# A four-layer graph network: attributes turned first, output products released bank by bank, and one multiply moved from GpSimd to VectorE

## The edit

- `turn` and `turned`: in layers 1 and 2 the attributes are turned and copied first, not last. The next load of attribute rows waits for the vectors' turn.
- Layer 3: a second DMA puts the 64 attribute columns into `XG[..., 0:64]`, beside the node's scalars. One turn of 128 columns and one copy handle both; the hidden product reads rows 0 to 63 and the scalar product rows 64 to 127.
- `outputs`, all layers: bank q waits for the copy of sum q alone, where all four waited for the fourth copy.
- Layers 1 to 3: the multiply of vectors and direction goes from GpSimd to VectorE (`dot_products`).

```diff
-    for L, (...) in enumerate(((128, 32, 0, 160), (128, 64, 64, 96), (128, 10, 100, 64), (64, 64, 64, 96))):
+    for L, (...) in enumerate(((128, 32, 0, 160), (128, 64, 64, 96), (128, 10, 100, 64), (128, 64, 64, 96))):
...
-        HSK = (128, 128, 128, 64)
+        HSK = (128, 128, 128, 128)
...
-                        on(sp, "p_at", L, i - 1, u)
+                        on(sp, "p_xtv", L, i - 1, u)
                 sp.dma_start(A[:, u, :, :], rows[i * 2 + u]).then_inc(row_ready[u], 16)
+                if L == 3:
+                    sp.dma_start(XG[:, u, :, 0:S], rows[i * 2 + u][:, :, A64:A64 + S]).then_inc(row_ready[u], 16)
...
-                    pool.wait_ge(row_ready[u], i * 16 + 16 * (HALF * L + 1))
+                    loads = 16 if L < 3 else 32
+                    pool.wait_ge(row_ready[u], i * loads + 16 * HALF * L + loads)
...
-                before(pool, "d_dt", L, i, u)
-                dot(XG[:, u, :, 2 * S:2 * S + V3], DOT[:, :, 0:V3], i, u, "d_er", "l_dot")
                 if L in L12:
+                    on(pool, "d_er", L, i, u)
                     pool.tensor_tensor(XG[:, u, :, 0:S], XG[:, u, :, S:2 * S], ...
...
             def turn(i, u):
                 ...
+                if L < 3:
+                    before(pe, "d_p1", L, i, u)
+                    flip(F[2], k_at, lambda q: A[:, u, q, ATC[L]:ATC[L] + k_at], "p_at")
                 before(pe, "d_p3", L, i, u)
-                flip(F[0], HSK[L], (lambda q: xs[:, q, 0:P]) if L < 3 else (lambda q: xs[:, q, S:2 * S]), "p_xts")
+                flip(F[0], P, lambda q: xs[:, q, 0:P], "p_xts")
                 before(pe, "d_p5" if L != 2 else "a_v", L, i, u)
                 flip(F[1], P, lambda q: xs[:, q, 2 * S:2 * S + P], "p_xtv")
-                before(pe, "d_p1", L, i, u)
-                flip(F[2], k_at, lambda q: A[:, u, q, ATC[L]:ATC[L] + k_at], "p_at")
...
             def scalars(i, u):
                 if L:
-                    on(pe, "a_at", L, i, u)
+                    on(pe, "a_at" if L < 3 else "a_xts", L, i, u)
                     ...
-                    product(F[3], "p_hid", W(f"fc{L}"), AT[0:k_at, u, :])
+                    product(F[3], "p_hid", W(f"fc{L}"), (AT if L < 3 else XTs)[0:k_at, u, :])
                 on(pe, "a_xts", L, i, u)
-                product(F[0], "p_hs", W(f"hs{L}"), XTs[0:HSK[L], u, :])
+                k_hs = 0 if L < 3 else S
+                product(F[0], "p_hs", W(f"hs{L}", r0=k_hs), XTs[k_hs:P, u, :])
...
             def outputs(i, u):
-                before(pe, "a_sum", L, i, u, per=Q)
                 on(pe, "d_p1", L, i, u)
                 for q in range(Q):
                     e = slice(q * P, (q + 1) * P)
+                    wait(pe, sems["a_sum"], i * (2 * Q) + (base("a_sum", L) * Q + u * Q + q + 1 - Q))
                     pe.matmul(O[:, q, 0:sw + V], P1[:, u, e], W(f"oab{L}"), ...)
...
             def turned(i, u):
-                move(XTs[0:HSK[L], u, :], F[0][0:HSK[L], :], "a_xts", "p_xts", i, u)
+                if L < 3:
+                    move(AT[0:ATR[L], u, :], F[2][0:ATR[L], :], "a_at", "p_at", i, u)
+                move(XTs[:, u, :], F[0][:, :], "a_xts", "p_xts", i, u)
                 move(XTv[:, u, :], F[1][:, :], "a_xtv", "p_xtv", i, u)
-                move(AT[0:ATR[L], u, :], F[2][0:ATR[L], :], "a_at", "p_at", i, u)
...
+            def dot_products(i, u):
+                before(dve, "d_dt", L, i, u)
+                on(dve, "d_er", L, i, u)
+                dve.tensor_tensor(xd(DOT[:, :, 0:V3]), xd(XG[:, u, :, 2 * S:2 * S + V3]), bd(ER[:, u, :, 0:3]), ALU.mult).then_inc(sems["d_dm"], 1)
...
             def dot(i, u):
-                on(dve, "l_dot", L, i, u)
+                on(dve, "d_dm", L, i, u)
...
                 if more:
                     cross_products(j, v)
+                if more2:
+                    dot_products(i + 1, u)
+                if more:
                     selectors(j, v)
                 if more2:
                     dot(i + 1, u)
```

More of the change, by code:

```diff
@@ L75, in put @@
         at += cols
-    for L, (hs, at_rows, hid, sw) in enumerate(((128, 32, 0, 160), (128, 64, 64, 96), (128, 10, 100, 64), (64, 64, 64, 96))):
+    for L, (hs, at_rows, hid, sw) in enumerate(((128, 32, 0, 160), (128, 64, 64, 96), (128, 10, 100, 64), (128, 64, 64, 96))):
         put(f"hs{L}", hs, P)
@@ L298, in events @@
                 sem(name)
-        events(ALL, "p_xts", "p_xtv", "p_at", "p_hs", "p_hv", "p_wab", "p_w3", "p_out", "p_sum",
-               "a_xts", "a_xtv", "a_at", "a_s2", "a_v", "a_sum", "d_p1", "d_p3", "d_car", "d_er",
-               "d_tb1", "d_v1", "l_dot", "d_dt")
+        events((0, 1, 2), "p_at", "a_at")
+        events(ALL, "p_xts", "p_xtv", "p_hs", "p_hv", "p_wab", "p_w3", "p_out", "p_sum",
+               "a_xts", "a_xtv", "a_s2", "a_v", "a_sum", "d_p1", "d_p3", "d_car", "d_er",
+               "d_tb1", "d_v1", "d_dt")
+        events(ZERO, "l_dot")
+        events(CONV, "d_dm")
         events(CONV, "p_hid", "a_hid", "a_msg_s", "d_kc")
@@ L777, in edge_sync @@
                     else:
-                        on(sp, "p_at", L - 1, HALF - 1, v)
+                        on(sp, "p_xtv", L - 1, HALF - 1, v)
             loop(sp, HALF, load)
@@ L1531, in edge_vector @@
                     direction(0, u)
+                    dot_products(0, u)
                     dot(0, u)
@@ L1905, in conv @@
         if L == 3:
-            put("hs3", 0, 0, ls, c_h)
-            put("hs3", 0, S, ls, c_h)
+            put("hs3", S, 0, ls, c_h)
+            put("hs3", S, S, ls, c_h)
         else:
```

## What the kernel has to compute

```python
rhat = edge_attr / norm(edge_attr)            # E x 3
w = relu(edge_feature @ W_fc1) @ W_fc2        # E x 64 -> 64 -> 224
w0, w1, w2, w3, w4 = split(w, [64, 128, 160, 192])
xs, xv = (s @ W_nl0)[dst], (v @ W_nl1)[dst]   # scalars, vectors at one end
out0a = w0 * xs
out0b = w3 * einsum('emi,ei->em', xv, sh1)    # vector . direction
out1a = (w1 * xs)[:, :, None] * sh1[:, None, :]
out1b = w2[:, :, None] * xv
out1c = w4[:, :, None] * cross(xv, sh1)
agg = segment_sum(concat(...), src)           # per node
out_s, out_v = agg_s @ W_out_s + skip_s, agg_v @ W_out_v + skip_v
```

## The kernel as it stood

| | before |
|---|---|
| time, median of 3 | 6414.39 us |
| the profiled execution's own time | 6392.14 us |
| span of the profile | 6390.2 us |
| TensorE products (PE) busy | 4682.8 us, 73% |
| TensorE weight loads (PEld) busy | 3581.3 us, 56% |
| VectorE (DVE) busy | 4290.7 us, 67% |
| ScalarE (ACT) busy | 2683.8 us, 42% |
| GpSimd (POOL) busy | 4424.7 us, 69% |
| mean granted TensorE clock | 0.867 of full speed |
| chain that ended last | PE 38%, POOL 22%, issue 15%, DMA 8%, ACT 7%, DVE 5% |

### Its profile

One profiled execution on the slowest core, in us unless ns is written; L12 is line 12 of the kernel. 1 busy time (PEld: TensorE's weight loads), 2 busy tenths in 40 slices (PEclk: granted clock), 3 DMA queues, 4 the chain that ended last, 5 costly groups with the idle time before them and its releaser, 6 DMA issues.

```text
span 6390.2 us, 104434 instructions
## 1 busy us (share of the span) xinstructions
PE 4682.8 (73%) x25280; PEld 3581.3 (56%) x25280; DVE 4290.7 (67%) x12296; ACT 2683.8 (42%) x6452; POOL 4424.7 (69%) x6661
## 2 busy tenths in 40 slices
PE   7788557777777775007998877688887769999776
PEld 3577445555555554004555577555557745555676
DVE  8888557777777775555666599644437855555688
ACT  0355323333333332443333367533336743333577
POOL 1477467777767774886666588777767867777588
PEclk9999878888888877558999988899988989999888
DMA  9544511111111112982222278522228832222587
GB/s 419 190 110 110 70 34 38 36 34 36 36 37 34 35 36 76 281 272 62 58 59 56 65 245 266 157 64 64 62 73 259 270 109 56 58 55 56 175 268 227
DMA packets 636449, 742.45 MB, mean 116 GB/s; under 512 B 245749, under 2 KB 479443, under 8 KB 629704
## 3 DMA queue, kind: packets, MB, share of 16 engines
q1 hardware_dynamic: 537160, 576.31, 29.9%
q0 software_dynamic: 99200, 165.16, 9.8%
HBM read 447.67 MB, written 311.60 MB: 119 GB/s over the span
## 4 chain that ended last, share of the span: by engine, by line
PE 38%; POOL 22%; issue 15%; DMA 8%; ACT 7%; DVE 5%; SPq 4%; POOLq 1%; DVEq 0%; ACTq 0%
PE ps_f L920 13%; POOL sb_RS L1735 5%; PE ps_o L997 4%; PE ps_o L991 4%; PE ps_o L980 3%; PE ps_o L976 3%; SPq L440 3%; POOL sb_XG L794 2%; PE ps_o L985 2%; DMA sb_GN<-agg_dst 2%; DMA sb_XD<-x_in,sb_A 2%; POOL sb_RST L838 2%; POOL sb_RS L1733 2%; POOL sb_XD L798 2%; ACT sb_M L1172 2%
## 5 line engine op out<-in xcount | busy, mean ns | idle before, releaser
L1688 ACT ACTIVATE sb_XI<-sb_XI,sb_NM,sb_RS 128x160 f32<-128x160 f32 x1600 | 701.6, 509 | 351.9 <-POOL sb_NM L1737 350.8
L1172 ACT COPY sb_M<-ps_o 128x192 f32<-128x192 f32 (+2 forms) x800 | 245.6, 307 | 910.5 <-PE ps_o L997 904.4
L991 PEld LDWEIGHTS ps_o<-sb_MSG,sb_SEL 128*128 128x128 f32 x1600 | 322.0, 224 | 502.4 <-issue 502.4
L991 PE MATMUL ps_o<-sb_MSG,sb_SEL 128*128 128x192 f32 (+2 forms) x1600 | 457.6, 373 | 169.5 <-issue 152.9
L1310 DVE TENSOR_TENSOR sb_P<-ps_f,sb_S 128x512 f32<-128x512 f32 x200 | 138.0, 690 | 560.4 <-PE ps_f L920 560.4
L885 POOL DMA_INDIRECT agg_dst<-sb_M,sb_IDX x400 | 406.7, 1017 | 151.7 <-issue 132.1
L794 POOL DMA_INDIRECT sb_XG<-x_a,sb_A x400 | 408.3, 1021 | 131.0 <-issue 122.3
L916 PE MATMUL ps_f<-sb_con,sb_XG 128*128 128x128 f32 (+1 forms) x1200 | 158.8, 276 | 462.2 <-DVE sb_XG L1288 462.2
L1735 POOL TENSOR_TENSOR sb_RS<-sb_RS,sb_con 128x4 f32<-128x4 f32 x400 | 423.9, 1060 | 33.3
L1639 PE MATMUL ps_f<-sb_con,sb_XI 128*128 128x128 f32 x1200 | 213.3, 306 | 318.2 <-DMA sb_GN<-agg_dst 184.3
L997 PE MATMUL ps_o<-sb_M,sb_CAR 128*128 128x192 f32 (+2 forms) x1500 | 431.2, 373 | 17.5 <-ACT sb_M L1172 0.2
(11 more groups left out here) (256 smaller groups left out, 14425.8 us busy)
## 6 DMA issues: line engine op xcount, KB each, us to landing
x_a<-sb_XI SPq DMA_DIRECT2D x200, 328.0 KB, 2.4
sb_XI<-x_a SPq DMA_DIRECT2D x200, 328.0 KB, 3.3
sb_GN<-agg_dst SPq DMA_DIRECT2D x200, 320.0 KB, 3.9
agg_dst<-sb_zeros SPq DMA_DIRECT2D x25, 1536.0 KB
agg_src<-sb_zeros SPq DMA_DIRECT2D x25, 1536.0 KB
sb_GN<-agg_dst SPq DMA_DIRECT2D x100, 384.0 KB, 3.8
sb_GN<-agg_src SPq DMA_DIRECT2D x100, 384.0 KB, 3.9
sb_XI<-x_in SPq DMA_DIRECT2D x100, 328.0 KB, 3.6
```

What stands on the lines that cost most here:

```text
L991: pe.matmul(to, SEL[:, u, q, :], MSG[:, u, q, 0:MW[L]], start=True, stop=False, skip_group_check=True)
L1172: act.copy(M[:, u, q, 0:MW[L]], O[:, q, MAT[L]:MAT[L] + MW[L]]).then_inc(sems["a_sum"], 1)
L1688: ins = act.activation(XI[:, v, q, 0:C], XI[:, v, q, 0:C], ACT.Identity, scale=RS[:, b, q:q + 1], bias=NM[:, b, q:q + 1])
```

## A guess before measuring

TensorE was taken to set the pace in layers 1 to 3. Gains of 50 + 70 + 95 + 15 = 230 us, less 10 for GpSimd's issue work in layer 2, gave 6195 us, range 6135 to 6270.

## Timing with the edit

The edit saved 3.8% of the run time.

The changed kernel takes 6166.91 us (median of 4 runs, 6166.04 to 6173.68) against 6410.02 us (4 runs, 6402.03 to 6416.5): ratio 0.9624, 95% interval 0.9607 to 0.964. That is 243 us by the medians.

A forecast was written before the change was run, and what follows sets the result against it.

The forecast's parts named there:

- TensorE's two waits in layer 1: Layer 1: hidden product's wait (0.92 us) and outputs' wait (0.45 us) go, 0.4 us becomes a new wait; 1.0 us a group, 50 us.
- Layer 2: Layer 2: both TensorE waits go and no such product waits on VectorE; 1.4 us a group, 70 us.
- 10 for GpSimd: Layer 2: 10 us taken off the gain for GpSimd's issue work becoming the limit.
- was not ahead: Layers 1 to 3: GpSimd loses 0.83 us a group by the moved multiply and was not the leading engine.
- a little more: Layer 2: slightly over 70 us if fewer of its three products take 4.64 instead of 3.01 us.
- Layer 3: Layer 3: both waits, fewer transposes and row halves, less copy and VectorE; 1.9 us a group, 95 us.
- 0.45 us for four transposes: Layer 3: four transposes are lost, 0.45 us a group.
- 1.0 for the two row halves: Layer 3: hidden and scalar product run in two row halves, four instructions in 1.06 us against 3.01 for six; 1.0 us.
- 0.3 for the copy still awaited: Layer 3: 0.3 us a group taken off the gain for the copy TensorE still awaits.
- 0.2 for VectorE: Layer 3: 0.2 us a group taken off the gain for VectorE, whose slack is 3.6 us less the product.
- Layer 0: Layer 0: the outputs' wait goes there too, 15 us.
- The way to a slower kernel: Low clock spreads to all five product slots, 0.55 us each over 125 groups: 345 us, about 6530 us; slower 0.03.

## Looking back

### Why the prediction was mostly right, and where its steps missed

The main cause of the gain is the new order of the turns: attributes turned and copied first in layers 1 and 2, and together with the scalars in layer 3. With the turns alone put back (in layer 3 the shared turn and the products in two row halves go with them) the kernel took 6359.02 us instead of 6166.91, so 192 of the 243 us depend on them: 20 us in layer 1, 94 in layer 2, 71 in layer 3, and the rest within the spread of layer 0. The output waits, put back alone, cost 66 us (6232.58 us), and the multiply, put back on GpSimd alone, 54 us (6220.62 us). These overlap and must not be added: the multiply moved by itself, with nothing else, made the kernel before 0.23% slower (6433.76 against 6418.02 us). It pays only after TensorE has been shortened: with all else changed, its return to GpSimd cost 0.3 us a group in layer 2 and 0.8 in layer 3. The time forecast was 6195 us; the measured one is 28 us below it.

**TensorE's two waits in layer 1: right.** The prediction read 0.92 us of idle time before the hidden product and 0.45 us before the outputs, took both away and gave 0.4 us back for the hidden activations on VectorE, 1.0 us a group and 50 us. Both idle times read 0.0 after, and the layer went from 14.66 to 13.64 us a group, 50.0 us. What was given back can be read from the turns put back alone: that cost 0.40 us a group of the 0.92, so about 0.5 us is given back. Of it 0.24 us is idle time of the weight product, whose weight loads wait 0.54 us for VectorE; the rest is in no idle time of the rows shown. The output waits put back alone cost 0.50 us, 0.45 forecast.

**Layer 2: near in its sum (70 us forecast less 10 for GpSimd, 75.5 measured), by luck; wrong in its parts.** The step that failed is that GpSimd "was not ahead", with only 10 us set aside for it. TensorE's waits alone would give 1.37 us off the 12.17 us of a full-clock group, an estimate of 10.8 us; the layer takes 11.53, GpSimd is busy or issuing in all of it, and TensorE waits 0.76 us a group. With one more GpSimd multiply a group the layer took 12.07 us, while with the 0.45 us output wait given back to TensorE it took 11.48: GpSimd sets its pace. Against the estimate that cost about 0.7 us a group, 36 us. What made up for it was sized "a little more" in the prediction: the clock. TensorE ran 95.6 us of this layer at 1.2 GHz before and 1.5 us after; the mean group was 13.08 us and the full-clock one 12.17, so 0.91 us a group, 45 us, is clock. In layer 3 the same reading (14.89 against 14.59 us) gives 15 us. With the turns put back both layers fell to half clock again (105.9 and 36.9 us); with the output waits or the multiply put back they did not (at most 2.2 us at half clock in either layer). So the turns brought the clock, not the output waits or the multiply; nor did it need the two row halves in layer 3, as with the scalar product over all 128 rows that layer spent 1.2 us at half clock. Two misses of 36 and 45 us in opposite directions made the sum come out.

**Layer 3: near in its sum (95 us forecast, 99 measured), partly by luck.** The prediction took off 0.45 us for four transposes, 1.0 for the two row halves and 0.92 and 0.45 for the two waits, and added 0.3 for the copy still awaited and 0.2 for VectorE. These terms make 2.3 us a group and not the 1.9 written; they make 1.9 only if the 1.0 us is meant to hold the transposes too. Measured at full clock:

| | forecast | measured |
|---|---|---|
| turn to first product (transposes, copies' wait) | 0.45 + 0.92 - 0.3 = 1.07 | 0.95 |
| two row halves | 1.0 | 0.82 |
| output wait | 0.45 | 0.59 |
| wait for VectorE | -0.2 | -0.63 |

The measured terms add up to 1.73 us, which is what a full-clock group lost (14.59 to 12.86 us); the clock gave 0.30 more. The term that was most mis-sized is VectorE's: TensorE stands 0.40 us after the products and its first sum is 0.23 us longer. With the scalar product over all 128 rows, so that it can't run beside the hidden product, layer 3 took only 0.18 us a group more, since 0.63 of the 0.82 us was spent waiting anyway. The prediction read VectorE's slack, 3.6 us, from its wait for the *weight* product; but the *sums* need VectorE's vectors, and the first two stand 0.66 us ahead of the weight product (5512.82 to 5513.47 us in the kernel before). How long VectorE's vectors are ready ahead of the first sum has to be read there.

**Layer 0: not seen.** The prediction gave it 15 us for its output wait. It took 1625.5 us before and 1624.5 after; three kernels with the old waits took 1625.5 to 1637.2 us there, five with the new ones 1617.2 to 1637.3, so a gain of some us can't be excluded. TensorE's idle time before the outputs, 18.9 us in the stage, did go; but its wait for VectorE further on in the group rose from 114.9 to 195.1 us. The layer's chain of waits runs mostly over GpSimd, its gathers and VectorE. From 1000 to 2400 us of the changed kernel, by line:

```profile
by line: issue 23.4%; POOL sb_RST L843 9.8%; POOL sb_XG L800 9.3%; DMA sb_XD<-x_in,sb_A 8.9%; POOL sb_XD L804 8.8%; DMA sb_A<-by_dst 7.9%; POOL sb_C L811 4.9%; DVE sb_MF L1454 4.0%; POOL sb_C L810 3.9%; POOL sb_DOT L816 3.9%; DVE sb_MB L145
```

**The way to a slower kernel**, the low clock spreading to all five product slots of a group, did not come; the clock moved the other way.

What stays open is why the clock fell in layers 2 and 3 and not in layer 1 before the change. All three had an idle spell before the hidden product in each group (0.93, 0.85 and 0.92 us), and TensorE was busy 89%, 90% and 90% of the stages. The Trainium skill, page "TensorE: Matmul & The Clock Gate", section "HAM oscillation — how this bites in real kernels", ties such falls to idle spells of TensorE, longer ones than these. Here the falls went away in layers 2 and 3 when the spell before the hidden product went or shrank (to 0.33 us in layer 3), but the same spell in layer 1 brought none. Nor does the length of a spell tell. In layer 2 of the kernel with GpSimd's scaling done twice, TensorE waited longer in each group, but before the turn of the attributes (33 groups):

```profile
PE ps_f L923 <- DVE sb_XG L1304: 43.6, 33, 1.5
```

That is 1.3 us each, and the layer spent 0.5 us at half clock. With the multiply back on GpSimd the spell there was 1.1 us, and the layer spent none at half clock. What differs, among other things, is where in the group the spell lies; whether that is what counts, no run here shows.

### What to carry to other kernels

Idle time of the leading engine is worth its full length only up to the next engine: add up busy and issue time of each engine for one turn of the loop first, and take the larger of what is left and that sum. Work moved off an engine that does not yet lead gained nothing alone here, and should be judged together with the change that makes that engine lead. Before an idle spell is booked as gain, check that the chain of waits of that very stage runs through it, and read the slack of a side chain at its earliest consumer.

### What the runs showed of the hardware

**A gather on GpSimd can take over twice as long beside VectorE's instructions with two SBUF operands.** In layer 1 of the changed kernel the mean gather rose to 1266 ns, from 1032 before, though nothing about the gathers had changed. GpSimd, then VectorE, one group (start us, us, instruction):

```profile
3200.98 2.46 POOL L800 DMA_INDIRECT sb_XG<-x_a,sb_A  x1 [0.16 <-issue]
3203.74 0.96 POOL L800 DMA_INDIRECT sb_XG<-x_a,sb_A  x1 [0.30 <-issue]
```

```profile
3200.80 0.54 DVE L1298 TENSOR_TENSOR sb_DOT<-sb_XG,sb_ER 128x384 f32<-128x384 f32 x1
3201.27 0.68 DVE L1319 TENSOR_TENSOR sb_SEL<-sb_con,sb_LAST 128x512 f32<-128x512 f32 x1
3201.87 0.68 DVE L1320 TENSOR_TENSOR sb_CAR<-sb_con,sb_CARRY 128x512 f32<-128x512 f32 x1
3202.47 0.58 DVE L1302 TENSOR_REDUCE sb_XG<-sb_DOT 128x128 f32<-128x384 f32 x1
```

The gather that starts inside VectorE's run of three instructions with two SBUF operands lasts 2.46 us; the next, beside other work of VectorE, 0.96. In this stage 47 of the 188 gathers start so, one a group, and took 2.24 us on average, all others 0.95. With the scaling doubled on GpSimd, the second scaling fell into that run and took 2.26 us instead of 0.62, and the gathers were back at 966 ns. So in this place the stall hits whatever GpSimd has there. In layer 1 it ate most of what the move freed: 0.85 us of multiply went, the scaling fell from 1.06 to 0.62 us because the same run no longer met it, the four gathers grew by 0.24 us each on average, and GpSimd's busy time went only from 9.95 to 9.66 us a group. The Trainium skill, page "SBUF — State Buffer", section "Who interferes with whom", says that a VectorE instruction with two SBUF inputs contends with a GpSimd instruction that reads SBUF; the trace agrees for the scaling, and shows the same for this indirect gather. Not every such meeting costs as much. A scatter of the same group started inside another run of such instructions (GpSimd, then VectorE):

```profile
3208.84 1.07 POOL L890 DMA_INDIRECT agg_dst<-sb_M,sb_IDX  x1 [0.30 <-issue]
```

```profile
3208.31 0.55 DVE L1359 TENSOR_TENSOR sb_C<-sb_C 128x384 f32<-128x384 f32 x1
3208.89 0.56 DVE L1361 TENSOR_TENSOR sb_MSG<-sb_MSG,sb_C 128x384 f32<-128x384 f32 x1
```

It took 1.07 us, and a gather in layer 2 that started inside such a run took at most 1.29 us. What decides between the two stays open.

**Two products in the two row halves cost about one.** In the group of layer 3 shown above, the four instructions of the hidden and the scalar product (64 rows each) took 1.13 us, and the two of the vector product over 128 rows 1.12 us:

```profile
5409.57 1.13 PE L925 MATMUL ps_f<-sb_XTs,sb_w 64*128 64x512 f32 x4 [0.33 <-ACT sb_XTs L1139]
5410.63 1.12 PE L925 MATMUL ps_f<-sb_XTv,sb_w 128*128 128x512 f32 x2
```

**Issuing indirect DMAs fills GpSimd.** Each takes about 0.95 to 1.05 us and 0.30 us of issue before it; eight a group are over 10 of layer 2's 11.53 us.
